# A graph layer with experts: TensorE's work in the experts stage in another order, row meta loaded by itself, small primers

**Profile.** The page is one execution under the profiler, slowest core; times in us unless marked ns, Lnnn a source line. Parts: engine busy times, 40 slices in busy tenths (PEclk is TensorE's granted clock), DMA queues, the critical chain, the costliest instruction groups (busy, mean ns, idle before and its releaser), DMA issues. The chain is left out here.

```text
span 2201.6 us, 41885 instructions
## 1 busy us (share of the span) xinstructions
PE 1807.6 (82%) x9801; PEld 1316.8 (60%) x9802; DVE 1288.6 (59%) x2921; ACT 556.5 (25%) x1147; POOL 1282.1 (58%) x1252
## 2 busy tenths in 40 slices
PE   1870788898989999999999799999978058989997
PEld 1860455555555556655665477777755047878886
DVE  2889344444545455555555599999956134555554
ACT  0554111111111111111111222222246024454553
POOL 1311677777777777777777255555447744444444
PEclk9999999999999999999999899999999569999999
DMA  3405777777777777777777333333245968787887
GB/s 140 165 0 214 228 237 237 232 231 238 235 232 234 236 234 236 236 233 234 232 237 223 110 115 114 105 110 114 90 149 206 350 138 154 156 174 155 167 145 133
DMA packets 166729, 407.62 MB, mean 185 GB/s; under 512 B 22699, under 2 KB 26796, under 8 KB 166702
## 3 DMA queue, kind: packets, MB, share of 16 engines
q0 software_dynamic: 87264, 261.88, 45.0%
q1 hardware_dynamic: 66018, 119.79, 16.1%
q10 hardware_dynamic: 13420, 25.65, 3.1%
HBM read 300.80 MB, written 106.44 MB: 185 GB/s over the span
## 5 line engine op out<-in xcount | busy, mean ns | idle before, releaser
L1505 POOL DMA_INDIRECT gathered<-gather_table,src_now x784 | 748.4, 955 | 288.5 <-issue 276.3
L1539 PE MATMUL ps_sum<-gathered,one_hot 128*128 128x512 f16 x1952 | 457.8, 382 | 78.0 <-DMA gathered<-gather_table,src_now 41.8
L1625 DVE TENSOR_SCALAR one_hot<-iota,tile_start,dst_col 128x128 bf16 x976 | 245.6, 334 | 243.7 <-issue 243.7
L1539 PEld LDWEIGHTS ps_sum<-gathered,one_hot 128*128 x1952 | 175.6, 98 | 321.4 <-issue 138.3
L1613 DVE TENSOR_TENSOR acc<-acc,ps_sum x245 | 168.6, 688 | 239.5 <-PE ps_sum L1539 237.4
L855 POOL DMA_INDIRECT out<-y,row_tokens x116 | 181.7, 1566 | 192.1 <-DVE y L1024 147.1
L142 PE MATMUL ps_qv<-w_qkv_thi,xn_tlo 128*128 128x512 f32 x392 | 172.8, 441 | 0.0
L247 POOL TENSOR_TENSOR acc<-proj_t,g 128x512 f32 (+1 forms) x49 | 63.6, 1297 | 169.7 <-DVE g L365 169.7
L142 PE MATMUL ps_qv<-w_qkv_thi,xn_thi 128*128 128x512 f32 x392 | 155.4, 396 | 0.0
L142 PE MATMUL ps_qv<-w_qkv_tlo,xn_thi 128*128 128x512 f32 x392 | 155.2, 396 | 0.0
L132 PE MATMUL ps_x_e<-ident,rows 128*128 128x128 f32 x432 | 62.2, 290 | 104.2 <-DMA rows<-sorted_rows 103.8
(11 more groups left out here) (313 smaller groups left out, 4098.0 us busy)
## 6 DMA issues: line engine op xcount, KB each, us to landing
rows<-sorted_rows SPq DMA_DIRECT2D x55, 516.0 KB
gathered<-gather_table,src_now POOLq DMA_INDIRECT x784, 4.2
q_rows<-q ACTq DMA_DIRECT2D x49, 256.0 KB, 3.8
proj_rows<-q_rows SPq DMA_DIRECT2D x49, 256.0 KB, 2.7
out<-acc SPq DMA_DIRECT2D x49, 256.0 KB, 2.1
x_rows_b<-in_x SPq DMA_DIRECT2D x48, 256.0 KB
proj_t<-in_x SPq DMA_DIRECT2D x48, 256.0 KB, 2.9
acc<-in_x ACTq DMA_DIRECT2D x6, 1792.0 KB, 16.7
```

The costliest lines, as they stand in the source:

```text
L1505: pool.indirect_dma_start(ring[:, g, e, :, :].rearrange("p a d -> p (a d)"), None, table, bass.IndirectOffsetOnAxis(src_now[b][:, g * GE + ...
L1539: last = pe.matmul(ps_sum[:, half, :], one_hot[:, half, e, :], ring[:, g, e, part, :], start=e == 0 and part == 0, stop=e == GE - 1 and pa ...
L1625: last = dve.tensor_scalar(one_hot[:, half, e, :], iota[:, :], start, dst_col[:, bass.ds(at * GE + e, 1)], ALU.add, ALU.is_equal)
```

**Timings so far.**

- time, median of 3 runs: 2200.4 us (2197.39 to 2201.28)
- the profiled execution: 2203.3 us, its span 2201.6 us
- TensorE busy: 1807.6 us (82%)
- VectorE busy: 1288.6 us (59%)
- GpSimd busy: 1282.1 us (58%)
- ScalarE busy: 556.5 us (25%)
- granted TensorE clock, mean: 0.967 of full speed
- row loads of the experts stage: 55, the first issued at 1776.0 us, the last at 2190.0 us

**Reference program.**

```python
def _L0_ffn_ref(x, Wg, W1, W2):              # x (1, 6250, 512), Wg (512, 8), W1 (8, 512, 256), W2 (8, 256, 512)
    router_logits = jnp.einsum('bsd,de->bse', x, Wg)
    top_logits, top_idx = jax.lax.top_k(router_logits, TOP_K)          # TOP_K = 2
    top_w = jax.nn.softmax(top_logits, axis=-1)
    combine = jnp.sum(jax.nn.one_hot(top_idx, E, dtype=x.dtype) * top_w[..., None], axis=-2)
    ...
    for e in range(E):
        h = jax.nn.silu(xt @ W1[e]) @ W2[e]
        out = out + cw[:, e:e + 1] * h
    return out.reshape(B, S, D)

xn = _layernorm(x, axis=-1)
x = x + _L0_gnn_ref(xn, ...) + _L0_mix_ref(xn[None], ...)[0]
x = x + _L0_ffn_ref(_layernorm(x, axis=-1)[None], L0_ffn_Wg, L0_ffn_W1, L0_ffn_W2)[0]
```

**Patch.** In the experts stage: TensorE's order for pair g becomes W1's second half of g, W2's first half of g, turn of g+2, W1's first half of g+1, W2's second half of g. The turned rows have two buffers, rows are loaded three pairs ahead, and the meta has a DMA and eight places of its own; the rows' buffer itself stays one. The last pair of an expert is a copy of its own, since it begins the next expert's W1. The next expert's weights are split before the first pair. The primers store 16 bytes each instead of whole slots. In the route stage: half of the zero rows go to fixed places before the scatters, and the scatters wait for them.

```diff
+METAS = 8
+LOADED_AHEAD = 3
...
@@ route, SyncE and GpSimd @@
+                for e in range(NEXP):
+                    first = e * REGION + 2 * P
+                    sp.dma_start(sorted_rows[first:first + 2 * P, :].rearrange("(t p) d -> p t d", p=P), pads[:, 2:4, :]
+                                 ).then_inc(padded, 16)
+                sp.wait_ge(padded, 16 * NEXP)
                 sp.wait_ge(zero_from_set, 1)
...
-                    sp.dma_start(sorted_rows[bass.ds(row, 4 * P), :].rearrange("(t p) d -> p t d", p=P), pads[:, :, :]
+                    sp.dma_start(sorted_rows[bass.ds(row, 2 * P), :].rearrange("(t p) d -> p t d", p=P), pads[:, 0:2, :]
                                  ).then_inc(zeroed, 16)
...
+                pool.wait_ge(padded, 16 * NEXP)
@@ experts, SyncE @@
                 def load(pair):
                     row = sp.value_load(pair_row[0:1, bass.ds(pair, 1)], min_val=0, max_val=NEXP * REGION - 2 * P)
-                    sp.dma_start(rows[:, :, :], sorted_rows[bass.ds(row, 2 * P), :]
-                                 .rearrange("(t p) d -> p t d", p=P)).then_inc(rows_loaded, 16)
+                    sp.dma_start(rows[:, :, :], sorted_rows[bass.ds(row, 2 * P), 0:D].rearrange("(t p) d -> p t d", p=P)
+                                 ).then_inc(rows_loaded, 16)
+                    place = bass.ds(pair % METAS, 1) if not isinstance(pair, int) else slice(pair, pair + 1)
+                    sp.dma_start(meta[:, place, :, :].rearrange("p a t m -> p (a t) m"),
+                                 sorted_rows[bass.ds(row, 2 * P), D:DW].rearrange("(t p) m -> p t m", p=P)
+                                 ).then_inc(meta_loaded, 16)
...
                     with sp.Fori(first, end) as g:
-                        sp.wait_ge(x_turned, 2 * g + 4)
+                        sp.wait_ge(meta_loaded, 16 * g + 16 * LOADED_AHEAD)
                         settle(sp)
-                        sp.wait_ge(meta_copied, g + 2)
+                        sp.wait_ge(x_turned, 2 * g + 2 * LOADED_AHEAD)
                         settle(sp)
-                        load(g + 2)
+                        load(g + LOADED_AHEAD)
@@ experts, GpSimd @@
-                pool.memset(y[:, :, :, :], 0.0).then_inc(tokens_set, 1)
+                for slot in range(SLOTS):
+                    pool.dma_start(primer[slot:slot + 1, :], ident[slot:slot + 1, 0:META]).then_inc(y_added[slot], 16)
...
+                for slot in (0, 2):
+                    pool.memset(y[:, slot, :, :], 0.0).then_inc(tokens_set, 1)
...
                 for slot in range(SLOTS):
-                    add_rows(slot, None)
-                    pool.reg_mov(landed[slot], 32)
-                for slot in range(SLOTS):
-                    pool.wait_ge(y_added[slot], 32)
+                    pool.reg_mov(landed[slot], 16)
+                    pool.wait_ge(y_added[slot], 16)
@@ experts, TensorE @@
+                def pair(g, b, following):
+                    first_layer(g, 1, b)
+                    second_layer(g, 0, b)
+                    turn_rows(g + 2)
+                    first_layer(g + 1, 0, following)
+                    second_layer(g, 1, b)
+
+                def expert(e, b, final):
+                    first, end = pairs_of_expert(pe, e)
+                    with pe.Fori(first, last_pair_of_expert(pe, e)) as g:
+                        pair(g, b, b)
+                    if not final:
+                        pe.wait_ge(weights_lo_set, 2 * e + 4)
+                        settle(pe)
+                    pair(last_pair_of_expert(pe, e), b, 1 - b)
@@ experts, ScalarE @@
+                def pair(g, use, b):
+                    high_s(g, 1)
+                    high_x(g + 2)
...
+                    high_s(g + 1, 0)
...
+                    if not final:
+                        act.wait_ge(y_ready, 2 * first + 1)
+                        settle(act)
+                        high_weights(e + 1, 1 - b)
@@ experts, VectorE @@
+                def pair(g, use, b):
+                    now = bass.ds(g % METAS, 1)
+                    low_s(g, 1)
+                    dve.wait_ge(h_ready, FC * g + 2)
+                    low_x(g + 2)
...
+                    low_s(g + 1, 0)
                     dve.wait_ge(y_free, use + 2)
...
+                    if not final:
+                        low_weights(e + 1, 1 - b)
```

More of the change, by code:

```diff
@@ L377, in route @@
 def route(nc, sb_in, keep, ps_in, sem, turns, settle, acc, stats, ident, w_gate, w1, w2, sorted_rows, out):
-    bounds = keep("bounds", [1, 4 * NEXP + 1], I32)
-    pair_row = keep("pair_row", [1, PAIRS + 2], I32)
-    pair_mark = keep("pair_mark", [P, PAIRS + 2], F32)
+    bounds = keep("bounds", [1, 5 * NEXP + 1], I32)
+    pair_row = keep("pair_row", [1, PAIRS + LOADED_AHEAD], I32)
+    pair_mark = keep("pair_mark", [P, PAIRS + LOADED_AHEAD], F32)
     pads = keep("pad_rows", [P, 4, DW], F32)
@@ L418, in route @@
         pair_start, shifts, pair_no, real_pair, ends_passed = (
-            sb(n, [P, PAIRS + 2], F32) for n in ("pair_start", "shifts", "pair_no", "real_pair", "ends_passed"))
-        reached, reached_steps = (sb(n, [P, PAIRS + 2, NEXP - 1], F32) for n in ("reached", "reached_steps"))
+            sb(n, [P, PAIRS + LOADED_AHEAD], F32) for n in ("pair_start", "shifts", "pair_no", "real_pair", "ends_passed"))
+        reached, reached_steps = (sb(n, [P, PAIRS + LOADED_AHEAD, NEXP - 1], F32) for n in ("reached", "reached_steps"))
         zero_from = sb("zero_from", [1, NEXP], I32)
@@ L453, in _ @@
                 for e in range(NEXP):
-                    row = sp.value_load(zero_from[0:1, e:e + 1], min_val=0, max_val=NEXP * REGION - 4 * P)
-                    sp.dma_start(sorted_rows[bass.ds(row, 4 * P), :].rearrange("(t p) d -> p t d", p=P), pads[:, :, :]
+                    row = sp.value_load(zero_from[0:1, e:e + 1], min_val=0, max_val=NEXP * REGION - 2 * P)
+                    sp.dma_start(sorted_rows[bass.ds(row, 2 * P), :].rearrange("(t p) d -> p t d", p=P), pads[:, 0:2, :]
                                  ).then_inc(zeroed, 16)
@@ L729, in _ @@
                 step(dve.tensor_single_scalar(pairs_j[:, :], pairs_i[:, :], 1, ALU.arith_shift_right))
-                couples, odd, lead = (slice(n * NEXP + 1, (n + 1) * NEXP + 1) for n in (1, 2, 3))
+                couples, odd, lead, last_pairs = (slice(n * NEXP + 1, (n + 1) * NEXP + 1) for n in (1, 2, 3, 4))
+                step(dve.tensor_scalar(bounds[:, last_pairs], ends[0:1, :], 1.0, None, ALU.subtract))
                 step(dve.tensor_copy(total[:, :], pairs_j[:, :]))
@@ L752, in experts @@
                       for m, k, n in ((1, C, FF), (2, FC, D)))
-        rows = sb("rows", [P, 2, DW], F32)
-        meta = sb("row_meta", [P, 4, 2, META], F32)
+        rows = sb("rows", [P, 2, D], F32)
+        meta = sb("row_meta", [P, METAS, 2, META], F32)
         tokens = sb("row_tokens", [P, SLOTS, 2], I32)
@@ L757, in experts @@
         side, weight = (sb(n, [P, 2], F32) for n in ("side_e", "weight_e"))
-        x_t = [sb(f"x_t{m}", [P, C, 2 * P], F32R) for m in ("hi", "lo")]
+        x_t = [sb(f"x_t{m}", [P, 2, C, 2 * P], F32R) for m in ("hi", "lo")]
         s = sb("s", [P, FC, 2 * P], F32)
@@ L761, in experts @@
         y = sb("y", [P, SLOTS, 2, D], F32)
+        primer = sb("primer", [SLOTS, META], F32)
         ps_x = [ps(f"ps_x_e{n}", [P, 512]) for n in (0, 1)]
         ps_h = [ps(f"ps_h{f}", [P, 512]) for f in range(FC)]
-        ps_mark = ps("ps_mark_e", [P, 512])
         ps_y = [ps(f"ps_y{n}", [P, 512]) for n in (0, 1)]
         weights_hi_set, weights_lo_set = sem("weights_hi_set"), sem("weights_lo_set")
-        weights_used, rows_loaded = sem("weights_used"), sem("rows_loaded")
-        meta_copied, tokens_set, squashed_set = sem("meta_copied"), sem("tokens_set"), sem("squashed_set")
+        rows_loaded, meta_loaded, x_turned = sem("rows_loaded"), sem("meta_loaded"), sem("x_turned_e")
+        tokens_set, squashed_set = sem("tokens_set"), sem("squashed_set")
         weight_step, weight_set = sem("weight_step"), sem("weight_set")
-        x_turned, x_hi_set, x_lo_set = sem("x_turned_e"), sem("x_hi_set_e"), sem("x_lo_set_e")
+        x_hi_set, x_lo_set = sem("x_hi_set_e"), sem("x_lo_set_e")
         h_ready, s_set, s_hi_set, s_lo_set = (sem(n) for n in ("h_ready", "s_set", "s_hi_set", "s_lo_set"))
@@ L794, in skipped_slots, with every_expert @@
             return now
+        def every_expert(eng, body):
+            with eng.Fori(0, NEXP // 2 - 1) as j:
+                for b in (0, 1):
+                    body(2 * j + b, b, False)
+            body(NEXP - 2, 0, False)
+            body(NEXP - 1, 1, True)
         with nc.Block() as block:
@@ new lines, in load @@
+                    place = bass.ds(pair % METAS, 1) if not isinstance(pair, int) else slice(pair, pair + 1)
+                    sp.dma_start(meta[:, place, :, :].rearrange("p a t m -> p (a t) m"),
```

(146 more changed lines are left out.)

41 lines of the change are left out of this document (14 added, 27 removed).

**Outcome.** The kernel needs nearly the same time, 0.41% more.

The changed kernel takes 2211.76 us (median of 5 runs, 2210.71 to 2213.96) against 2200.4 us for the kernel before in the same session: ratio 1.0041, 95% interval 1.0022 to 1.006. It is slower by about 9 us by this ratio and by 11.4 us between the medians; 2193 us were predicted.

What follows compares the result with a forecast made beforehand. The prediction took the load-turn-load loop through the one rows buffer to bound the experts stage. Its terms summed as 2200.4 - 18 + 7 + 4 = about 2193 us, 8 times in 10 between 2176 and 2216 us.

Steps and rivals of the forecast that it cites:

- a loop through the one rows buffer: Experts stage from about 1780 us: load 4.71 us, eight turns 1.11, next load; a pair takes 6.89 us.
- TensorE's own work: Experts stage: TensorE busy 278.91 us in 300, 6.6 us for each of about 42 pairs, little less than the loop.
- another order on TensorE can't shorten this loop: Experts stage: with one rows buffer kept, reordering TensorE can only take out what disturbs the 6.89 us loop.
- small primers bring the fifth row load forward by 11 us: Experts stage's start: the fifth row load leaves near 1805 us instead of 1815.96, a gain of 11 us.
- the new order costs one more trip of the loop at the end: Experts stage's end: turning two ahead puts one more turn of the loop before the end, costing 7 us.
- the order gains 6 us by taking the weights' split out of the way of y's eviction: Experts stage: the next expert's weights' split no longer stands uncovered before y's eviction, gaining about 6 of 29 us.
- the own meta load costs 4 to 5 us: Experts stage's load loop: 256 more 16-byte pieces per pair and a wait before the next row load, 0.1 us a pair.
- The strongest way to the slower side: Experts stage: meta landing 1 us after the turns adds 0.5 to 0.7 us to each of 53 pairs, ending near 2222 us.
- The early zero rows: Before the scatters: half of the zero rows leave a stretch whose transfer engines are full, gaining 1 us.

**Why the prediction was wrong.**

The prediction was 2193 us, 0.3% faster; measured were 2211.76 us, 0.4% slower. The main cause is TensorE's new order: with that order put back (and with it the other engines' order, loads two pairs ahead and the weights' split inside an expert's first pair), and every other part of the change kept, the kernel took 2190.87 us, 0.6% less than before, so the order costs 21 to 22 us and the rest gains 12. Point by point:

- That a loop through the one rows buffer (load, eight turns, next load, 6.9 us in an undisturbed trip) bounds the stage: right, but with little behind it. In the kernel with the old order put back, loading each half of the buffer again after its own four turns brought TensorE's waits for rows from 14.3 to 3.3 us in 340 us, and the kernel only from 0.9943 to 0.9883 of the time before. TensorE's own work had been read too low: the 278.91 us in 300 were shared among about 42 pairs, 6.6 us each, but 41 row loads were issued in that window, which makes 6.8 us, next to the loop's 6.89.
- That another order on TensorE can't shorten this loop: right. That it leaves the loop as it is, which the sum took for granted, was not: see the failed step below.
- That small primers bring the fifth row load forward by 11 us: the size is right, 11.0 us in the changed kernel, and 10.9 us with the small primers alone in the old kernel. In the changed kernel that was luck, as the primers had little to do with it: with the old primers put back there, first to fifth load took 31.5 us instead of 29.0, and the kernel 2212.37 us, the same within the intervals.
- That the new order costs one more trip of the loop at the end, 7 us: right, 7.9 us, since rows are turned two pairs ahead and W2 of the last pair waits for one more dummy turn.
- That the order gains 6 us by taking the weights' split out of the way of y's eviction: wrong, and this is the step that failed. The 50 trips from the fifth to the 55th load took 379.9 us in the new order against 365.7 in the old one with the rest equal, 14.2 us more: 5.8 us because rows landed later after their issue (5.05 us instead of 4.93), 6.5 because the turns began later after the landing (0.44 us instead of 0.31) and 2.1 because the next load left later after the turns. The split only moved: it now stands in front of the s part that W2's second half needs (six waits, 5.7 us in 340 us). And y's eviction has 1.44 us of W1 to hide behind instead of 3.9 us, so that a late y slot stops TensorE (8.6 us of waits for it, 8.0 of them at the one expert with an odd number of pairs, where GpSimd stores an empty slot first; the old order waited 6.2 us there). The prediction looked at what the order uncovers, not at what it covers less; the distance in TensorE's order between a bank's last matmul and its next use could have been counted from the diff. How much of the 14.2 us each of the two brings was not tested, and why the rows land later stays open.
- That the own meta load costs 4 to 5 us: wrong in sign. In the changed kernel it landed after the end of the turns in one of the 50 trips, by 0.3 us, and beside the small primers in the old order it made the 50 trips about 6 us shorter (371.8 to 365.7 us), because the next load no longer waits for VectorE's copy of the meta: from the end of the turns to the next load passed 0.98 us on average instead of 1.30. Turns that began 0.31 us after the landing instead of 0.10 took part of that back.
- What wasn't in the sum: GpSimd's drain at the end of the block, 6.86 us instead of 1.23, brought by the small primers (+5.6 us; with the old primers put back in the changed kernel it is 1.23 again). That cost stood in no row of the kernel before.
- The strongest way to the slower side that was named, a meta load that lands after the turns, did not happen: it landed 1.0 us before the turns' end at the median. The time ended on that side by other ways.
- The early zero rows were worth about 0.5 us from the route's start to the first row load (169.7 to 169.2 us), where 1 us was forecast.

The forecast was -7 us and the profiled executions differ by +10.7. The terms that missed: +20 for the order (-6 forecast, +14 measured), -11 for the meta load (+4.5 forecast, -6 measured), +5.6 for the drain, +0.9 for the extra trip, +3.0 for the stages ahead, which the change doesn't touch, and +0.5 for the zero rows. Together they are +19 where 17.7 are to be explained; the loop in the old order is itself uncertain by some 2 us between executions (374.0 us before, 371.8 with small primers alone).

The Trainium skill, in "DMA: Bandwidth & Descriptors", section "Anatomy of one DMA — SWDGE (gpsimd) path", gives for a DMA issued from GpSimd a fit of about 2.0 us and the bytes over 436 GB/s. Used as an estimate for SyncE's loads, it makes 3.2 us for 512 KB and 2.6 us for 256 KB. Here, beside accumulating stores, they landed after 4.93 us and, for each half, 4.42 us on average in the old order: later by 1.7 and 1.8 us, with a difference of 0.51 us where the fit has 0.60. The two halves were in flight together, so this is no clean test of either term; but it shows how little sooner a half lands.

**What to carry to other kernels.**

Where a single buffer makes load, use and next load a loop, find that loop's trip first and ask of each part of a change whether it is in it; a new order of the consuming engine takes nothing out of it but can add to it (14.2 us in 50 trips here), and being one stage further ahead costs one more trip at the end. Before interleaving stages on TensorE, count for every PSUM bank how much work lies between its last matmul and its next use, in ordinary turns and at the seams: here it fell from 3.9 to 1.44 us. And bundle less: this change held 12 us of gain under 22 us of loss.

**What the runs showed of the hardware.**

- GpSimd's closing drain went with what its queue issued in the block. In the experts' block it took 1.228 us in both kernels whose GpSimd issued indirect DMAs alone (8 primers among them), and 6.862 us in all five whose four plain 16-byte DMAs stood in the primers' place. In the route stage's block, with 98 indirect DMAs, it took 8.07 us in every kernel, so the kind of DMA alone doesn't tell its length. What sets it was not found.
- Small pieces cost the transfer engines next to nothing. The own meta load adds 256 pieces of 16 bytes per pair. From 1880 to 2180 us the queue's packets, bytes and share of the 16 engines' time were, before and after:

```profile
q1 hardware_dynamic: 14346, 25.85, 26.8%
```

```profile
q1 hardware_dynamic: 25316, 25.52, 28.4%
```

  That is 1.6% of 16 times 300 us, 77 us, for 10970 packets more: 7 ns each. Between two kernels that both have the old order, without and with the own meta load, the share went from 27.3% to 28.3% for 11163 packets more, 4 ns each. The Trainium skill ("DMA: Bandwidth & Descriptors", section "Why small descriptors are slow (HBM only)") names a fixed cost per packet and per descriptor; here it stayed too small to be seen in the loop: the row loads landed after 4.93 us with the own meta load beside them and after 4.94 without, both in the old order.
- The stages ahead of the change, the same in all kernels, ended anywhere from 1606.3 to 1611.4 us in seven profiled executions: half of the difference that was to be explained, and a reason to compare stage by stage.
